# The attended rows meet q W2 instead of W2: one f32 product opens z, and q W2 is made once for all sequences

**Trace summary.** The page is one execution under the profiler, slowest core; times in us unless marked ns, Lnnn a source line. Parts: engine busy times, 40 slices in busy tenths (PEclk is TensorE's granted clock), DMA queues, the critical chain, the costliest instruction groups (busy, mean ns, idle before and its releaser), DMA issues. The chain is left out here.

```text
span 1310.3 us, 44455 instructions
## 1 busy us (share of the span) xinstructions
PE 1269.2 (97%) x19170; PEld 1119.3 (85%) x19170; DVE 940.3 (72%) x2163; ACT 578.0 (44%) x1181; POOL 432.1 (33%) x418
## 2 busy tenths in 40 slices
PE   9999999999999999999999999995899999999996
PEld 7878888888888888888888888884799999999995
DVE  5666666666666666666666666684499999999996
ACT  5323332333223233332332323221688888888782
POOL 0121220211112112111111111110457887777775
PEclk9999999999999999999999999998799999999998
DMA  6001111011010110101111110011112112222211
GB/s 201 11 18 40 46 35 43 18 38 39 19 43 18 36 42 19 39 22 34 32 30 36 26 34 22 23 51 52 39 38 63 57 54 62 64 64 64 65 41 41
DMA packets 57545, 56.16 MB, mean 43 GB/s; under 512 B 9315, under 2 KB 51718, under 8 KB 57350
## 3 DMA queue, kind: packets, MB, share of 16 engines
q1 hardware_dynamic: 57062, 52.80, 13.8%
q10 hardware_dynamic: 288, 0.52, 0.1%
HBM read 36.51 MB, written 16.78 MB: 41 GB/s over the span
## 5 line engine op out<-in xcount | busy, mean ns | idle before, releaser
L696 POOL TENSOR_TENSOR prob<-prob,rowinv 128x512 f32<-128x512 f32 x64 | 67.4, 1054 | 511.2 <-DVE rowinv L568 511.2
L575 DVE STREAM_TRANSPOSE probT<-prob 32x512 f32<-32x512 f32 x256 | 180.0, 703 | 40.3 <-POOL prob L696 37.7
L288 PE MATMUL proj_ps<-xT_hi,w_hi 128*128 128x512 f32 x512 | 207.8, 406 | 0.9 <-DVE qT L540 0.6
L288 PE MATMUL proj_ps<-xT_hi,w_lo 128*128 128x512 f32 x512 | 200.4, 391 | 0.1
L288 PE MATMUL proj_ps<-xT_lo,w_hi 128*128 128x512 f32 x512 | 199.7, 390 | 0.0
L373 PE MATMUL o_ps<-wo_hi,vecT_hi 128*128 128x256 f32 x512 | 143.4, 280 | 2.8 <-DVE vecT_lo L634 2.8
L373 PE MATMUL o_ps<-wo_hi,vecT_lo 128*128 128x256 f32 x512 | 143.1, 280 | 0.0
L373 PE MATMUL o_ps<-wo_lo,vecT_hi 128*128 128x256 f32 x512 | 142.9, 279 | 0.0
L471 ACT ACTIVATE prob<-prob 128x512 f32<-128x512 f32 x64 | 40.4, 632 | 224.8 <-DVE prob L559 224.8
L554 DVE TENSOR_REDUCE rowmax<-score_ps 128x16 f32<-128x512 f32 x64 | 44.3, 692 | 111.8 <-PE score_ps L342 111.7
L501 ACT ACTIVATE vecT_hi<-vecT_ps 128x1024 fp32r<-128x1024 f32 x64 | 65.7, 1027 | 119.2 <-PE vecT_ps L357 118.9
(11 more groups left out here) (171 smaller groups left out, 3342.0 us busy)
## 6 DMA issues: line engine op xcount, KB each, us to landing
x_res<-in_x_rows_dram SPq DMA_DIRECT2D x64, 128.0 KB, 2.1
y_rows<-y_nat SPq DMA_DIRECT2D x256, 32.0 KB, 1.6
c_nat<-y_rows SPq DMA_DIRECT2D x32, 256.0 KB, 2.8
out_dram<-y SPq DMA_DIRECT2D x64, 128.0 KB, 1.8
x_cols<-in_xT_dram SPq DMA_DIRECT2D x15, 512.0 KB, 4.2
cqT<-in_ctxT_dram SPq DMA_DIRECT2D x32, 77.0 KB, 2.4
q_nat<-in_ctx_dram SPq DMA_DIRECT2D x32, 77.0 KB
qT<-in_L_attn_Wkv_dram SPq DMA_DIRECT2D x2, 512.0 KB, 7.5
```

The source lines that it names most:

```text
L288: ins = pe.matmul(dst[:], w[:, j, k, cols], t[:, k, :], start=(m == 0), stop=(m == 5))
L575: ins = dve.transpose(probT[b * L:(b + 1) * L, :, (b % 2) * L:(b % 2 + 1) * L], prob[b * L:(b + 1) * L, :, :])
L696: pool.tensor_tensor(prob[:], prob[:], rowinv[:].unsqueeze(2).broadcast_to([P, NH, L]), ALU.mult).then_inc(prob_done, 1)
```

**Old kernel.**

- time, median of 3 (us): 1311.78 (1311.44 to 1312.06)
- profiled execution: its own time, its span (us): 1312.08, 1310.3
- busy share of the span: PE 97%, DVE 72%, ACT 44%, POOL 33%
- granted TensorE clock, mean: 0.986

**Computes.**

```
x = layernorm(x + attention(x))                        # 32 x 256 tokens, D = 256; attention over the 32, 16 heads
cq = einsum('bcd,bqd,d->bcq', c, q, w_cq) + b_cq       # c = x (32 x 256 x 256), q = ctx (32 x 77 x 256)
s  = (c @ w_c + b_c)[:, :, None] + (q @ w_q + b_q)[:, None, :] + cq
a  = softmax(s, axis=2);  c2q = a @ q
b_att = softmax(max(s, axis=2), axis=1);  q2c = b_att @ c
z  = concat([c, c2q, c * c2q, c * q2c]) @ W_l.T + b_l  # W_l.T is W1; W2; W3; W4, 256 rows each
x  = layernorm(x + z)
x  = layernorm(x + tree(x))    # gates, 256 leaf products, leaf values, Wout
```

**Modification.** Since a (q W2) = (a q) W2, q W2 is made once for all 32 x 77 = 2464 rows (20 blocks of up to 128 rows, two f32 products each): three blocks at the end of the attention stage, one before the first cross step, 16 in the steps -2 to 1. The rows go through DRAM and come back with a bias row as row 78, next to a row of ones in aT. One f32 product for each half then opens z, a step before the rest of it; z has two places in each bank. The halves of u = c2q, its six products by W2 and the bias product of each z go. w_q . q is made by VectorE in the attention stage (20 blocks), goes through DRAM, and is added to the scores by VectorE; the scores' two products with wq_rows go. q is tilted (g_mat) in five blocks, not per sequence. Small operations move from VectorE to ScalarE (smax, both veps, q2), and the order of the step changes.

```diff
@@ project
-                    three(z_ps[ct], lambda a, k: u_r[u][a][:, k, rows], lambda b, k: w2[b][:, k, :], True, False)
-                    pe.matmul(z_ps[ct], cst["ones_r"][:], cst["bias_r"][:], start=False, stop=False)
...
+                def weigh_rows(j):
...
+                    for k in range(KT):
+                        ins = pe.matmul(job_ps(j), block_of(j * P // TOK)[:, k, cols], cst["w2"][:, k, :], start=(k == 0),
+                                        stop=(k == KT - 1))
+                    ins.then_inc(qw_done, 1)
+
+                def begin_z(t, ct):
+                    after(pe, aT_copied, t)
...
+                    pe.wait_ge(qw_in[[lo <= t < hi for lo, hi in GROUPS].index(True)], 16)
+                    pe.matmul(z_ps[ct][:, t % 2, :], aT[:, ct * P:(ct + 1) * P], qw[:, t, :], start=True, stop=False)\
+                        .then_inc(aqw_done, 1)
@@ scores
-                    for k in range(KT):
-                        pe.matmul(s_ps, cst["wq_rows"][:, k, :], qT[t % 2][:, k, :].unsqueeze(1).broadcast_to([P, CT, NQ]),
-                                  start=(k == 0), stop=False)
@@ TensorE's step
                     if live(t + 1):
                         attend(t + 1)
+                        begin_z(t + 1, 0)
+                    if live(t - 2):
+                        turn_leaves(t - 2)
                     if live(t):
                         project(t, 1)
...
                     if live(t - 1):
                         gate(t - 1)
+                    if live(t + 1):
+                        begin_z(t + 1, 1)
@@ VectorE
+                    dve.tensor_tensor(s_ps, s_ps, sq[:, t * NQ:(t + 1) * NQ].unsqueeze(1).broadcast_to([P, CT, NQ]), ALU.add)\
+                        .then_inc(s_full_done, 1)
...
-                        dve.tensor_tensor(u_r[v_][1][:], c2q_ps[:], f(u_r[v_][0][:]), ALU.subtract).then_inc(u_lo_done, 1)
@@ ScalarE
-                        act.activation(u_r[(t + 1) % 2][0][:], c2q_ps[:], ACT.Copy).then_inc(u_hi_done, 1)
```

More of the change, by code:

```diff
@@ L36 @@
 W23_AT, LEAF_AT = BT, 2 * BT
+ROWS = L * NQ
+NJ = -(-ROWS // P)
+LEAD = 3
+SQ_AT, SQ_OUT_AT, Q0_AT = 8, 50, 2
+QBLOCKS = -(-ROWS // TOK)
+FIRST_PRODUCTS = 10
+JOBS = {-2: (4, 5, 6), -1: (7, 8, 9, 10), 0: (11, 12, 13, 14), 1: (15, 16, 17, 18, 19)}
+GROUPS = ((0, 4), (4, 11), (11, 18), (18, L))
+TILT_AT = {1: 1, 6: 2, 11: 3, 17: 4}
+SQ_PARTS = 4
 TAIL = NT - BT
@@ L39, with job_rows @@
 PER_T = 6
+def job_rows(j):
+    return min(P, ROWS - j * P)
 def f(ap):
@@ L89, in decoder_layer @@
         y_rows = nc.dram_tensor("y_rows", (L, NB, D), F32, kind="Internal").ap()
+        sq_row = nc.dram_tensor("sq_row", (ROWS,), F32, kind="Internal").ap()
+        qw_rows = nc.dram_tensor("qw_rows", (ROWS, D), F32, kind="Internal").ap()
         cst = dict(ident=sb("ident", [P, P]), neg_half=sb("neg_half", [P, 2]))
-        for name in ("w2", "w3", "gate", "leafw"):
+        for name in ("w3", "gate", "leafw"):
             for part in ("hi", "lo"):
@@ L95, in decoder_layer, with attention @@
         cst["w4"] = sb("w4", [P, KT, D])
-        cst["vec3"] = sb("vec3", [P, 3, KT])
+        cst["vec2"] = sb("vec2", [P, 2, KT])
         cst["consts"] = sb("consts", [P, 3])
         cst["const"] = sb("const", [P, 1])
-        cst["wq_rows"] = sb("wq_rows", [P, KT, P])
+        cst["eps"] = sb("eps", [P, 1])
         cst["ones"] = sb("ones", [P, P])
[L101 to L104, removed]
+        cst["wout_b"] = sb("wout_b", [P, D])
+        cst["w2"] = sb("w2", [P, KT, D])
+        cst["q0T"] = sb("q0T", [P, KT, TOK])
+        cst["qw_lead"] = sb("qw_lead", [P, LEAD, D])
+        small = (w_cq, b_cq, w_c, b_c, w_q, b_q, Wout_b)
         big = (WlT, fWq, routersT, leafT, WoutT)
         y_stored = [sem(f"y_stored{u}") for u in range(2)]
-        attention(nc, sem, xT, x_rows, Wq, Wkv, Wo, small, big, cst, y_rows, y_stored)
-        cross_and_tree(nc, sem, ctx_in, ctxT, cst, y_rows, y_stored, out)
-def attention(nc, sem, xT, x_rows, Wq, Wkv, Wo, small, big, cst, y_rows, y_stored):
+        lead_copied = sem("lead_copied")
+        q0_in, w2_in, sq_stored, lead_stored = sem("q0_in"), sem("w2_in"), sem("sq_stored"), sem("lead_stored")
+        attention(nc, sem, xT, x_rows, Wq, Wkv, Wo, small, big, cst, y_rows, y_stored, ctx_in, qT_all, sq_row, qw_rows,
+                  (q0_in, w2_in, sq_stored, lead_copied, lead_stored))
+        cross_and_tree(nc, sem, ctx_in, qT_all, b_l, cst, y_rows, y_stored, sq_row, qw_rows,
+                       (q0_in, w2_in, sq_stored, lead_stored), out)
+def attention(nc, sem, xT, x_rows, Wq, Wkv, Wo, small, big, cst, y_rows, y_stored, ctx_in, qT_all, sq_row, qw_rows, early):
+    q0_in, w2_in, sq_stored, lead_copied, lead_stored = early
+    q_rows = ctx_in.rearrange("b q d -> (b q) d")
     with ExitStack() as ctx:
@@ L239, in _ @@
                         load_x(T // BT + 2)
+                    if T == Q0_AT:
+                        sp.dma_start(wq_row[:], w_q.partition_broadcast(P)).then_inc(wq_in, 16)
+                        sp.dma_start(cst["w2"][:], by_rows(WlT[D:2 * D, :])).then_inc(w2_in, 16)
+                        sp.dma_start(cst["q0T"][:], by_rows(qT_all)[:, :, 0:TOK]).then_inc(q0_in, 16)
+                    if T % 2 == 0 and 0 <= (T - SQ_AT) // 2 + 1 < NJ:
+                        j = (T - SQ_AT) // 2 + 1
+                        if j > 0:
+                            sp.wait_ge(sq_done, j)
+                        sp.dma_start(q_row[0:job_rows(j), :], q_rows[j * P:j * P + job_rows(j), :]).then_inc(q_row_in, 16)
+                    if T == SQ_OUT_AT:
+                        sp.wait_ge(sq_done, NJ)
+                        full = (NJ - 1) * P
+                        sp.dma_start(sq_row[0:full].rearrange("(j p) -> p j", p=P), sq_all[:, 0:NJ - 1])\
+                            .then_inc(sq_stored, 16)
+                        sp.dma_start(sq_row[full:ROWS].rearrange("(p j) -> p j", j=1), sq_all[0:ROWS - full, NJ - 1:NJ])\
+                            .then_inc(sq_stored, 16)
+                    if T == SQ_OUT_AT + 4:
+                        sp.wait_ge(sq_stored, 32)
                     if T == W23_AT:
                         sp.wait_ge(xlo_done, T // BT + 2)
-                        sp.dma_start(raw["w2"], by_rows(WlT[D:2 * D, :])).then_inc(w23_in, 16)
-                        sp.dma_start(raw["w3"], by_rows(WlT[2 * D:3 * D, :])).then_inc(w23_in, 16)
+                        sp.dma_start(raw["w3"], by_rows(WlT[2 * D:3 * D, :])).then_inc(w3_in, 16)
                     if T == W23_AT + 2:
-                        sp.wait_ge(w23_lo, 2)
+                        sp.wait_ge(w3_lo_done, 1)
                         load_x(T // BT + 2)
@@ L399, in fuse_leaves @@
                         for half in range(2):
-                            ins = pe.matmul(dst, cst["ones"][0:1, :], cst["bias_raw"][0:1, 1, :], start=False,
+                            ins = pe.matmul(dst, cst["ones"][0:1, :], cst["wout_b"][0:1, :], start=False,
                                             stop=(half == 1))
@@ L435, in _ @@
                 project_out(NT - 1)
+                pe.wait_ge(w2_in, 16)
+                pe.wait_ge(q0_in, 16)
+                pe.wait_ge(gate_split, 1)
+                emptied(2)
+                pe.wait_ge(sub_done, NT)
+                for j in range(LEAD):
+                    for k in range(KT):
+                        ins = pe.matmul(lead_ps(j), cst["q0T"][:, k, j * P:(j + 1) * P], cst["w2"][:, k, :], start=(k == 0),
+                                        stop=(k == KT - 1))
+                    ins.then_inc(lead_done, 1)
             def qk_home(q):
@@ L532, in _ @@
                                scale=2.0 ** -DEPTH).then_inc(fused_hi, 1)
+                for j in range(LEAD):
+                    act.wait_ge(lead_done, j + 1)
+                    act.activation(cst["qw_lead"][:, j, :], lead_ps(j), ACT.Copy).then_inc(lead_copied, 1)
             @block.vector
@@ L631, in _, with weigh_rows @@
                     qk_out(q)
+                def weigh_rows(T):
+                    j = (T - SQ_AT) // 2
+                    if T % 2 or not 0 <= j < NJ:
+                        return
+                    n = job_rows(j)
+                    dve.wait_ge(wq_in, 16)
+                    dve.wait_ge(q_row_in, 16 * (j + 1))
+                    dve.tensor_tensor_reduce(q_row[0:n, :], q_row[0:n, :], wq_row[0:n, :], 1.0, 0.0, ALU.mult, ALU.add,
+                                             sq_all[0:n, j:j + 1]).then_inc(sq_done, 1)
                 def context_lo(T):
@@ L659, in _ @@
                     norm_out(T - 1)
+                    weigh_rows(T)
                     v_out(T + 1, 0)
@@ L703, in cross_constants @@
                         chain(pool.tensor_tensor(part, part, ident[:], ALU.add))
-                    for k in range(KT):
-                        chain(pool.tensor_scalar(cst["wq_rows"][:, k, :], cst["ones"][:], cst["vec3"][:, 2, k:k + 1], None,
```

(139 more changed lines are left out.)

190 lines of the change are left out of this document (97 added, 93 removed).

**Outcome.** The edit cost 0.53% of the run time.

The kernel got slower: 1319.5 us (1316.44 to 1322.0, five runs) against 1311.78, a ratio of 1.0053 with a 95% interval of 1.0035 to 1.0070. The profiled execution took 1319.93 us, its span is 1318.1.

What follows compares the result with a forecast made beforehand. TensorE was taken to bound the cross step, busy 40.00 of 40 us. 1311.8 - 41 (32 shorter steps) + 4 (in-order waits) + 8 (q W2 remaining) = 1283 us, range 1272 to 1298 us.

Steps and rivals of the forecast that it cites:

- The step of the prediction that failed: Cross step: TensorE's saving of 1.29 us a step counts in full until another engine takes over.
- the new 10.1 us: Cross step: forecast length after the change, with VectorE, ScalarE (near 9.4 us) and GpSimd (9.2 us) all below it.
- some 4 us in all: Cross step: total cost set aside for in-order waits among engines this full.
- The expected 41 us for 32 steps: Cross step: TensorE sheds 1.64 and 0.53 us, gains 0.88 us; 1.29 us saved a step, 41 us over 32.
- held by TensorE: Cross step before the change: TensorE sets the pace, busy 40.00 of 40 us, step 11.37 us.
- VectorE's relief: Cross step: VectorE, at 10.6 us a step, must get shorter and does, losing u's low half and several small operations.
- The making of q W2: At the seam: 20 blocks at 0.88 us, some 18 us of TensorE; 10 us vanish in waiting time, 8 us remain.
- to hide the row sums: Attention stage: VectorE's row sums should stay hidden; no time was added for them.
- The way to a slower kernel named in the prediction: Cross step: VectorE, ScalarE and GpSimd handovers hold 11.4 us; q W2 adds 8 us: 1320 us; slower overall 0.06.
- The 0.06 given to a slower kernel: Whole kernel: chance of slower 0.06, against 0.91 for faster by over 0.2% and 0.03 for within 0.2%.

**Why the prediction was wrong.**

The forecast was 1283 us; it came to 1319.5, against 1311.78 before.

**The main cause: the changed kernel's step is held by a ring of handovers through VectorE, ScalarE and GpSimd, not by TensorE.** By the rows the change took 1.2 us net out of TensorE's 11.37 us step (2.17 out, 0.95 in), and the step became 11.27. In the changed kernel's trace the maximum over the spread row maxima, its exponential, the sums, q2, the scaling of W4, GpSimd's sum, difference and rstd, y2, the exponentials of the next scores, VectorE's leaves, the residual sum and the statistics lead back to the same maximum of the next step in exactly 11.27 us. Taking 8 more products a step (0.94 us) from TensorE left the step at 11.27 us and the kernel at 1320.0. Moving that one maximum ahead of the residual sum and the statistics on VectorE, no work changed, brought the step to 10.71 us and the kernel to 1302.25. Moving two small operations of ScalarE, 0.3 us each, behind the exponentials brought it to 10.91 us and 1307.83.

**The step of the prediction that failed** is the one from busy time to the new step. It let TensorE's saving count in full "until another engine takes over", compared the engines' busy time ("All of them lie under the new 10.1 us") and set aside "some 4 us in all" for waits, with nothing to work that out from. The busy times were reckoned well: VectorE has 8.1 us a step after the change, ScalarE and GpSimd 9.3 each. The waits were not: the ring is 11.27 us long, 1.2 us over the 10.1, which is some 38 us over 32 steps (an estimate) where 4 were set aside. A sum of one engine's busy time can't show such a ring, since it can be as long as the step while each of its engines also idles. The expected 41 us for 32 steps became 3.6 us over 25 of them (285.66 to 282.10 us).

**The kernel before** was held by TensorE, as the prediction said, but by little. With nothing but the products by W2, the bias and the two products with wq_rows left out of TensorE's stream, its step was 11.11 us and it took 1303.3 us against 1313.05: of 2.17 us only 0.26 counted. What took over there was VectorE's own stream, 10.5 us of busy time and gaps of at most 0.12 us; the prediction had VectorE at 10.6 us and said that it had to get shorter.

The Trainium skill, "Perfetto Trace Analysis", section "Identifying the Most-Contended Engine", takes the engine with the highest occupancy for the most contended one, judges TensorE by the busy share of its weight loads (and by its arithmetic against the peak) instead of that of its matmuls, and says to optimise the most contended engine first. By matmuls and by weight loads TensorE was the busiest here, 40.00 and 39.68 of 40 us, and it had 0.26 us a step to give before the next limit.

**What the change itself put on the ring.** It moved smax and the second veps from VectorE to ScalarE, ahead of the exponentials, and their 0.36 us there count in full. What they cost on VectorE before was not measured alone. It also put GpSimd's w_lo ahead of the first rstd, which stood in front of it before; in the lap read here rstd starts 0.34 us after the veps that it needs is done (1107.49 to 1107.83), so by the rows this order may cost up to that. No run tests it. That the changed kernel's 11.27 us are more than the 11.11 of the old order with TensorE cut is in keeping with both, but is argued, not shown.

**VectorE's relief** was right: its busy time fell from 37.31 to 28.89 of 40 us. By itself it gained nothing, since the ring of the changed kernel, 11.27 us, is longer than the 11.11 us that VectorE's old stream allowed. With the maximum moved, the step of 10.71 us is below that.

**The making of q W2** cost more than the seam's total shows. A block takes 0.91 us (940.80 to 941.71) against the 0.88 forecast. Of 18 us, 10 were to vanish in TensorE's waiting time and 8 to remain; the first six sequences take 79.31 us against 69.61 before, 9.7 more. That this is near 8 is luck: with 17 of the 20 blocks left out they take 65.92, so the blocks cost 13.4 us, and the rest of the change saved 3.7 there. Of some 15.5 us (17 blocks of 0.91) only about 2 vanished. The rows show two reasons. At the seam's start TensorE does wait, but the blocks can't use that time, since their part of q has not arrived: the first of three waits 4.99 us for its load, and 6.9 of the 13.4 us arise there. Later the blocks stand in TensorE's stream between one step's scores and the next step's turning of a, and wait for copies that VectorE makes only after the leaves (2.99 us at one block). No run moved the load or the copies alone.

**The attention stage** was to hide the row sums. c of the first sequence is turned 1.4 us later. The sums themselves cost TensorE nothing that shows: from 40 to 700 us it did 12087 matmuls against 12079 before. A halt of TensorE soon after their store is 2.6 us long (below).

**The way to a slower kernel named in the prediction** (handovers hold the step at 11.4 us, q W2 comes on top, 1320 us) comes near to what happened, but is not all of it: TensorE did hold the step before, VectorE's stream stood 0.26 us behind it, and the ring that holds the step now was measured in the changed kernel's order alone. The 0.06 given to a slower kernel was the misjudgement: all that the prediction has against it is TensorE's full busy share, which says that no idle time is left, not that a second limit is far.

**What to carry to other kernels.**

A full engine tells what the step can't be shorter than, not how far down the next limit lies. Before pricing a cut on the busiest engine, look for that limit twice. First in the next busiest engine's own stream, its gaps counted in (11.11 us here for 10.5 us of busy time). Then, in the order that the change will have, walk one lap of the software pipeline from an operation to itself a step later, through data and through each engine's order, and add up its rows. A lap longer than the step you forecast is the limit, and an instruction moved off it (0.56 us a step for one move here) can be worth more than work removed elsewhere. Where work is moved to an engine with idle time, look at what stands behind it there. Where work is to fill waiting time, look whether its operands are there by then.

**What the runs showed that was not expected.**

In the changed kernel TensorE halts in the middle of a run of matmuls of the attention stage, 10 to 15 us after the store of w_q . q, which goes out as single elements (2638 of the 3115 packets between 735 and 752 us are under 512 B). SyncE's and TensorE's timeline of the kernel after (`issue`: no releaser that the profile shows):

```profile
736.14 0.44 SPq L278 DMA_DIRECT2D sq_row<-sq_all  x1
```

```profile
749.00 0.31 PE L403 MATMUL vecT_ps<-probT,v 64*64 64x64 f32 x2 [2.59 <-issue]
```

Such halts stand between 746 and 752 us in all five other kernels with this store, of 0.25 to 1.53 us, and not in the kernel before nor in its cut form. What ties the halt to the store was not tested. The five runs of the changed kernel also spread over 5.6 us, those of the kernel before over 1.5; that the halt's length is part of this is a guess.

What holds the step at 10.71 us, once neg_m is moved, was not tested by a run, except that 0.94 us less of TensorE's work changed nothing. By the rows of that kernel the ring still closes, from neg_m at 1105.36 to neg_m at 1116.07: as before as far as the exponentials, then through ScalarE's scaling of a (ends 1115.32) and TensorE's turning of a and spread of smax (1115.37 to 1116.03). VectorE's leaves end at 1116.00, so both ways arrive together.
